# Blocks of 256 destinations, and the third layer streamed over the blocks of the second product

## The chip, the cores and the metric

One core of a Trainium2 chip runs the whole program. The metric is device time in microseconds of one execution; the median of three runs is 14196.5 us before the change.

## What is computed

A graph of 12500 nodes and 412500 edges, sorted by destination, passes four layers. Each is `x = x + layer(relu(layernorm(x)))` on rows of 32 numbers. Only the third and the fourth concern this change:

```python
def _L2_gnn_ref(x, W, b, edge_src, edge_dst):        # third layer: mean of neighbours
    summed = segment_sum(x[edge_src], edge_dst)
    cnt = segment_sum(ones, edge_dst)
    neigh_mean = summed / maximum(cnt, 1.0)[:, None]
    return relu(concatenate([x, neigh_mean], axis=1) @ W + b)

def _L3_gnn_ref(x, edge_index, Wq, Wk, Wv, Wo):      # fourth layer: attention over the edges
    Q, K, V = x @ Wq, x @ Wk, x @ Wv
    scores = sum(Q[receiver] * K[sender], axis=1) * scale
    smax = segment_max(scores, receiver); alpha = exp(scores - smax[receiver])
    alpha = alpha / (segment_sum(alpha, receiver)[receiver] + 1e-06)
    return x + segment_sum(alpha[:, None] * V[sender], receiver) @ Wo
```

The first layer needs sums over the neighbours too, once in the direction of the edges and once against it.

## The kernel before

Nodes are padded to 12800, as 128 partitions by 100 (`NB`). The adjacency counts are built once as a dense table F of 12800 x 12800 numbers of two bytes, in blocks of `DB` = 320 destinations (`BW` = 160 windows of two). There are 40 blocks. Each is a row per partition of 100 x 320 numbers; even blocks lie in `F0`, odd ones in `F1`. The program is a row of stages with a barrier between them (`Phase`), and each names its tiles by two or three letters:

- `build_adjacency` (`ba`): VectorE compares keys with a line of numbers (`ba_hp` 2048 columns, `ba_hm` 3200), TensorE multiplies, and 16 windows at a time two evictions write `ba_blk`. ScalarE does those of a block but units 6 and 16 of 20 (`MINE`), which VectorE does. GpSimd scatters the degrees beside it (`EXD`), one indirect DMA after the other.
- `adjacency_product` (`d0`), the first product: F streams through five tiles of 10 rows while TensorE multiplies by the node rows, held as three parts of two bytes (`parts`, 96 columns); `DegreeSums` runs beside it (VectorE's comparisons, `JB` = 27 steps a group).
- `adjacency_transposed_product` (`tp`): TensorE transposes 128 x 128 pieces of F, VectorE and ScalarE evict them (`tp_flip`), and TensorE adds them up with 96 columns of `parts`. Two tiles of 640 destinations; each is filled by two DMAs of 320 beside each other.
- `product_pass` (`fp`): the second layer, not touched.
- `adjacency_product` again (`d2`), the second product: four tiles of 25 rows, `parts` as the stationary operand, 320 columns of F moving, the result copied to `Z`.
- `fold_parts` (`fh`) adds the three parts, `mean_layer` (`fm2`), `norm_relu` (`n3f`), `attention_inputs` (`qdf`, then stores of queries `QT` and of keys with values `KV`). `dense` does the small products, four columns of nodes at a time.
- `attention_pass` (`atf`): GpSimd gathers a row of `KV` per edge, 3224 indirect DMAs of 128 rows. `gather_rows` puts the 100 scatters of the queries to the first edge of each node (`EX`) between the gathers of the first round. The sync queue loads `ex` only when all of them have landed.

SP's queue carries the plain loads and stores, in program order; GpSimd's queue the indirect ones. Waits on semaphores set all other order.

Of the kernel before, what the change touches and what calls it, by code (L numbers as in the profile page):

```python
# [14 lines left out]
F32 = mybir.dt.float32  # L15
# [6 lines left out]
P = 128  # L22
# [34 lines left out]
BW = 160  # L57
# [4 lines left out]
JB = 27  # L62
# [747 lines left out]
class Starts:  # L810


    def __init__(self, m, ph, spread, rows, table, first):
        self.m, self.spread, self.rows, self.table, self.first = m, spread, rows, table, first
        self.put, self.got = ph.sem("put"), ph.sem("got")
# [5 lines left out]
    def scatter(self, pool, j):  # L821

        if j > 0:
            pool.wait_ge(self.put, 16 * j)
# [3 lines left out]
    def finish(self, pool):  # L828
        pool.wait_ge(self.put, 16 * NB)
        pool.wait_ge(self.got, 16)  # L830
# [883 lines left out]
def attention_pass(nc, m, a, name, *spread):  # L1714
# [3 lines left out]
    with Phase(nc, name) as ph:  # L1718
# [388 lines left out]
def build_adjacency(nc, m):  # L2107
# [4 lines left out]
    MINE = (6, 16)  # L2112
    with Phase(nc, "ba") as ph:
# [29 lines left out]
        def _(dve):  # L2143
# [4 lines left out]
            with dve.Fori(0, BLOCKS // 2) as i:  # L2148
                n.enter(i, 2)
                for b in range(2):  # L2150
                    at = bass.ds((i * 2 + b) * BW, BW)
# [79 lines left out]
def adjacency_product(nc, m, name, parts, width, Z, R=4, pieces=4, job=None):  # L2231
# [4 lines left out]
    with Phase(nc, name) as ph:  # L2236
# [37 lines left out]
        def _(act):  # L2274
            act.sem_inc(kept, 2)
            with act.Fori(0, BLOCKS // 2) as i:
                for b in range(2):
                    act.wait_ge(taken, i * (2 * pieces) + (b + 1) * pieces + R)
                    nc.scalar.copy(Z[0:width, bass.ds((i * 2 + b) * DB, DB)], ps[b][0:width, 0:DB]).then_inc(kept, 1)
# [8 lines left out]
def fold_matrix(nc, m):  # L2288


    with Phase(nc, "fm") as ph:
        dv = ph.sem("dv")
        block = ph.ctx.enter_context(nc.Block())

        @block.vector
        def _(dve):
            v = nc.vector
            link = linker(dve, dv, Steps())
            f, row = m["fold"], m["rowid"]
            link(v.tensor_tensor(f[:, 0:D], m["ident"][:, 0:D], m["ident"][:, D:2 * D], ALU.add))  # L2300
            link(v.tensor_tensor(f[:, 0:D], f[:, 0:D], m["ident"][:, 2 * D:3 * D], ALU.add))
            link(v.tensor_scalar(f[:, D:D + 1], row[:, :], float(3 * D), None, ALU.is_equal))


def fold_parts(nc, m, name, Z, width, finish, steps, first=0, last=D):


    W = last - first
    Q = 20
    with Phase(nc, name) as ph:  # L2310
        ps = [ph.ps(f"ps{b}", [P, Q, W] if W > 8 else [P, Q, 16]) for b in range(2)]
        dv, made, used = (ph.sem(k) for k in ("dv", "made", "used"))
        block = ph.ctx.enter_context(nc.Block())

        @block.tensor
        def _(pe):
            for g in range(NB // Q):
                if g >= 2:
                    pe.wait_ge(used, g - 1)
                for c in range(Q):  # L2320
                    j = g * Q + c
# [494 lines left out]
```

## Time and profile before

| | us |
|---|---|
| median of 3 runs (14194.12 to 14197.45) | 14196.54 |
| the profiled execution | 14233.85 |
| its span in the trace | 14232.1 |

| engine | busy us | share of the span |
|---|---|---|
| TensorE (PE) | 6025.5 | 42% |
| VectorE (DVE) | 8380.0 | 59% |
| ScalarE (ACT) | 3001.1 | 21% |
| GpSimd (POOL) | 6942.6 | 49% |

Shares over the whole span say little here, since the stages follow each other. PEld is TensorE's weight load, SPq the sync queue. "Idle before" is the time in which an engine had nothing under way ahead of an instruction, and the name behind the arrow is what ended it.

### The profile page before, as it was taken

The page shows a single profiled execution, that of the slowest core. Times are in us where ns is not written, and L with a number is a line of the kernel's source. Part 1 is how long each engine was busy: PE and PEld are TensorE (multiplying, and loading weights), DVE is VectorE, ACT ScalarE, POOL GpSimd, SP SyncE. Part 2 cuts the span into 40 slices and gives each one's busy share as a digit, 9 for nine tenths or more (in the row PEclk, how much of TensorE's full clock was granted, in tenths as well). Part 3 has the DMA queues.
Part 4 walks back from the last instruction along what each step waited for, and adds up shares of the span by engine and source line. Part 5 has one row for each costly group of instructions (what it writes and reads, how often), then busy time and mean ns, then how long its engine had stood idle before and what let it go on. Part 6 is the DMA issues. An engine that isn't in the chain of part 4 may idle for free. (4 is left out here: it accounts for less than half of the span.)

```text
span 14232.1 us, 145085 instructions
## 1 busy us (share of the span) xinstructions
PE 6025.5 (42%) x50009; PEld 4324.5 (30%) x50009; DVE 8380.0 (59%) x10647; ACT 3001.1 (21%) x3296; POOL 6942.6 (49%) x7014
## 2 busy tenths in 40 slices
PE   4355549988864555555555552772000000000000
PEld 3344437778862222222222221661000000000000
DVE  8899987744447999999999992001222222222222
ACT  0178750035541111111111110001111111111110
POOL 4121000000007777777777762003777777777775
PEclk9899989989987888888888886995555555555555
DMA  5155559979971111111111112990122222222221
GB/s 225 42 248 245 248 238 417 417 208 279 286 221 37 38 38 42 40 38 38 39 43 38 38 34 111 428 389 22 50 54 54 54 51 56 51 56 51 56 51 29
DMA packets 919581, 1814.93 MB, mean 128 GB/s; under 512 B 155188, under 2 KB 744658, under 8 KB 891346
## 3 DMA queue, kind: packets, MB, share of 16 engines
q1 hardware_dynamic: 676578, 1529.12, 29.4%
q0 software_dynamic: 224928, 175.95, 7.4%
q10 hardware_dynamic: 18000, 108.97, 1.9%
q8 instruction: 34, 0.56, 0.0%
q14 instruction: 41, 0.34, 0.0%
HBM read 1300.87 MB, written 512.64 MB: 127 GB/s over the span
## 5 line engine op out<-in xcount | busy, mean ns | idle before, releaser
L865 POOL DMA_INDIRECT fp_g<-HT,fp_ix x3224 | 3210.4, 996 | 3235.5 <-DMA fp_ix<-src 2222.4
L865 POOL DMA_INDIRECT atf_g<-KV,atf_ix x3224 | 3051.1, 946 | 1002.9 <-issue 983.4
L1492 PE MATMUL fp_psW<-fp_v,fp_hid 128*128 128x512 f32 x3224 | 1815.1, 646 | 1868.4 <-DVE fp_p L1562 1864.6
L1904 PE MATMUL acf_psT<-ident,acf_pad 128*128 128x128 f32 x3 | 0.9, 439 | 4231.4 <-DVE acf_pad L1865 4231.4
L1810 DVE TENSOR_TENSOR atf_prod<-atf_qo,atf_g 128x1664 f32<-128x1664 f32 x62 | 117.3, 1892 | 2018.9 <-DMA atf_g<-KV,atf_ix 2018.7
L2265 PE MATMUL d_ps<-d_tiles,parts 128*96 128x320 bf16 x8000 | 1175.2, 301 | 304.3 <-DMA d_tiles<-F 304.3
L1492 PEld LDWEIGHTS fp_psW<-fp_v,fp_hid 128*128 128x128 f32 x3224 | 583.8, 202 | 2325.0 <-issue 1722.6
L1904 PEld LDWEIGHTS acf_psT<-ident,acf_pad 128*128 128x128 f32 x3 | 0.5, 212 | 4232.6 <-DVE acf_pad L1865 4232.6
L2128 ACT CAST ba_blk<-ba_ps 128x1600 bf16<-128x1600 f32 x720 | 1058.8, 1570 | 399.0 <-PE ba_ps L2178 399.0
L2265 PEld LDWEIGHTS d_ps<-d_tiles,parts 128*96 128x96 bf16 x8000 | 942.9, 123 | 504.6 <-DMA d_tiles<-F 402.0
L1562 DVE TENSOR_TENSOR fp_p<-fp_psW,fp_vp 128x256 f32<-128x256 f32 x2418 | 1040.8, 486 | 0.0
L2178 PE MATMUL ba_ps<-ba_hm,ba_hp 128*128 128x200 bf16 x6400 | 752.0, 270 | 576.9 <-DVE ba_hm L2009 193.8
L1545 DVE TENSOR_REDUCE fp_pq<-fp_p 128x128 f32<-128x1024 f32 x806 | 974.3, 1209 | 0.0
L1441 ACT ACTIVATE fp_hid<-fp_psH,fp_c 128x256 f32<-128x256 f32 x806 | 373.7, 473 | 2647.2 <-PE fp_psH L1479 2647.2
L2453 DVE COPY tp_flip<-tp_tr 128x1024 bf16<-128x1024 bf16 x750 | 428.6, 599 | 642.9 <-PE tp_tr L2527 642.9
L2178 PEld LDWEIGHTS ba_ps<-ba_hm,ba_hp 128*128 128x128 bf16 x6400 | 573.6, 105 | 755.2 <-DVE ba_hm L2009 361.1
L2453 ACT COPY tp_flip<-tp_tr 128x1024 bf16<-128x1024 bf16 x750 | 628.6, 872 | 559.9 <-PE tp_tr L2527 559.7
L2009 DVE TENSOR_TENSOR ba_hm<-ba_line,ba_pairs 128x3200 bf16<-128x3200 bf16 x400 | 726.6, 1816 | 0.0
L2527 PE MATMUL tp_tr<-tp_identb,tp_tiles 128*128 128x128 bf16 x10000 | 653.9, 222 | 105.9 <-DMA tp_tiles<-F 87.9
L1806 DVE TENSOR_TENSOR_SCAN atf_qo<-atf_same,atf_qm 128x848 f32<-128x848 f32 x124 | 232.2, 1918 | 753.7 <-ACT atf_qm L1773 753.7
L1494 PE MATMUL fp_psW<-fp_b2p,fp_ones 128*128 128x512 bf16 x1612 | 638.4, 396 | 0.0
L2527 PEld LDWEIGHTS tp_tr<-tp_identb,tp_tiles 128*128 128x128 bf16 x10000 | 583.5, 99 | 125.7 <-issue 82.9
(365 smaller groups left out, 10367.5 us busy)
## 6 DMA issues: line engine op xcount, KB each, us to landing
F<-ba_blk SPq DMA_DIRECT2D x40, 8000.0 KB, 20.7
d_tiles<-F SPq DMA_DIRECT2D x400, 800.0 KB, 8.1
tp_tiles<-F SPq DMA_DIRECT2D x200, 1600.0 KB, 11.0
d_tiles<-F SPq DMA_DIRECT2D x160, 2000.0 KB, 15.4
SC<-atf_rows ACTq DMA_DIRECT2D x62, 884.0 KB
EX<-hw_zero SPq DMA_DIRECT2D x64, 806.0 KB
fp_ef<-in_efT SPq DMA_DIRECT2D x62, 832.0 KB, 4.6
fp_g<-HT,fp_ix POOLq DMA_INDIRECT x3224
```

Of the source, the lines that this page charges most:

```text
L865: pool.indirect_dma_start(out=g[:, b, c, :], out_offset=None, in_=table, in_offset=bass.IndirectOffsetOnAxis(ap=ix[:, b, c:c + 1], axis=0) ...
L1441: nc.scalar.activation(hid[:, lb % 2, :], psH[lb % 2][:, 0:2 * P], ACT.Relu, bias=c1[:, 0:1]).then_inc(relued, 1)
L1492: nc.tensor.matmul(two, hid[:, k, h * P:(h + 1) * P], v2[:, :, :].rearrange("p r w -> p (r w)"), start=True, stop=False)
L1494: last = nc.tensor.matmul(two, ones[:, :], b2p[:, :, :].rearrange("p r w -> p (r w)"), start=False, stop=True)
L1545: v.tensor_reduce(pq[:, :, c:c + Q, :], p2[:, k, :, :, :].rearrange("p x r (o j) -> p x (r o) j", o=MUL), AX, ALU.add).then_inc(summed, 1)
L1562: last = v.tensor_tensor(p2[:, k, 1 + x, :, :].rearrange("p r (o j) -> p r o j", o=MUL), psW[k][:, :, 192:256].rearrange("p r (o j) -> p r ...
L2009: return v.tensor_tensor(to.rearrange("p k (w o) -> p k w o", o=2), line[:, None, 0:width].rearrange("p k (w o) -> p k w o", o=2).to_broad ...
L2128: return copy(blk[:, b, :, d0:d0 + UNIT * WD].rearrange("p s (w d) -> p w s d", d=WD), ps[j % 2][:, :, 0:LEN].rearrange("p w (s d) -> p w ...
L2178: last = nc.tensor.matmul(ps[u][:, w, 0:LEN], hp[:, g % 2, s, :], hm[:, g % 2, s, :], start=True, stop=True)
L2265: last = nc.tensor.matmul(ps[b][0:width, 0:DB], parts[:, s, 0:width], tiles[:, r % R, k, :], start=(s == 0), stop=(s == NB - 1))
L2453: copy(flip[:, c % 2, first * P:(first + size) * P], tr[u][:, 0:size * P]).then_inc(kept[u], 1)
L2527: last = nc.tensor.transpose(tr[u][:, t * P:(t + 1) * P], tiles[:, b, first + t, ch * P:(ch + 1) * P], identb[:, :])
```

## The change

1. Blocks have 256 destinations (`BW` = 128): 50 blocks for 40, F has the same size. `JB` is 22, `MINE` only unit 6 of the now 16. The first 25 blocks lie in `F0`, the others in `F1`.
2. The transposed product loads one block per tile into five tiles.
3. The second product is replaced by `mean_stream` (`ms`). It streams F in pieces of 10 rows through ten tiles. A piece of F is now the stationary operand, 128 x 128, with the 96 columns of `parts` moving. So the sums lie by node and not by feature. After each block VectorE adds the three parts and goes through the mean layer, the norm, and queries, keys and values for these 256 nodes, with four small products that TensorE does between the pieces of the next block. `Z`, `fold_matrix` and `fold_parts` are gone.
4. GpSimd scatters the queries of a block to `EX` in that stage. The attention pass has no scatters left and `ex` is loaded at once.

```diff
-BW = 160
+BW = 128
-JB = 27
+JB = 22
...
@@ class Starts, scatter
+        if self.scattered:
+            return
...
@@ attention_pass, sync
-            sp.wait_ge(starts.put, 16 * NB)
+            if not starts.scattered:
+                sp.wait_ge(starts.put, 16 * NB)
...
@@ build_adjacency
-    MINE = (6, 16)
+    MINE = (6,)
...
+def mean_stream(nc, m, a, parts):
+    W, R, PIECES, QW = 3 * D, 10, 10, 3 * D
+    CH, PIECE, HALF = DB // P, NB // 10, BLOCKS // 2
...
+        @block.sync
+            sp.wait_ge(zeroed, 4)
+            for c in range(CH):
+                for k in range(2):
+                    sp.dma_start(w[TWO * k + D * c:TWO * k + D * c + D, c, :], a["Ws"][D * k:D * k + D, :]).then_inc(loaded, 16)
+                for k, key in enumerate(("Wq", "Wk", "Wv")):
+                    sp.dma_start(wq[D * c:D * c + D, c, k * D:(k + 1) * D], a[key]).then_inc(loaded, 16)
+            sp.dma_start(bias[:, :], a["bs"].to_broadcast([P, D])).then_inc(loaded, 16)
+            with sp.Fori(0, HALF) as i:
+                for b in range(2):
+                    for r in range(PIECES):
+                        sp.wait_ge(taken, i * STEP + b * PIECES + r + 1)
+                        sp.dma_start(tiles[:, r, :, :], m[f"F{b}"][bass.ds(i, 1), :, r * PIECE:(r + 1) * PIECE, :]
+                                     .rearrange("o p s d -> p (o s) d")).then_inc(landed[r], 16)
+            sp.wait_ge(put, BLOCKS)
+            sp.dma_start(m["QT"].rearrange("(p j) f -> p j f", p=P), m["agg"][:, :, :]).then_inc(kept, 16)
...
+        @block.gpsimd
+            for n in range(BLOCKS):
+                pool.wait_ge(put, n + 1)
+                for c in range(CH):
+                    j = (n // 2 + n % 2 * HALF) * CH + c
+                    if n or c:
+                        pool.wait_ge(begun, 16 * (n * CH + c))
+                    pool.indirect_dma_start(out=m["EX"], out_offset=bass.IndirectOffsetOnAxis(ap=m["ixStart"][:, j:j + 1], axis=0),
+                                            in_=m["agg"][:, j, :], in_offset=None).then_inc(begun, 16)
...
+        @block.tensor
+            tail = {1: turn, 3: mix, 6: turn_new, 8: ask}
+            def pair(i, b, first):
+                pe.wait_ge(folded, i * 2 + b + 1)
+                mm(acc[b][:, 0:CH * W], zb[:, 0:P], zb[:, 0:CH * W], start=True, stop=False)
+                for r in range(PIECES):
+                    pe.wait_ge(landed[r], i * 32 + (b * 16 + 16))
+                    for k in range(PIECE):
+                        for c in range(CH):
+                            last = mm(acc[b][:, c * W:(c + 1) * W], tiles[:, r, k, c * P:(c + 1) * P], parts[:, r * PIECE + k, 0:W],
+                                      start=False, stop=False)
+                    last.then_inc(taken, 1)
+                    if r in tail and not (first and b == 0):
+                        tail[r](i * 2 + b)
...
@@ adjacency_transposed_product
-        tiles = ph.sb("tiles", [P, 2, SG, SB], BF16)
+        tiles = ph.sb("tiles", [P, R, SG, DB], BF16)
...
-                        for h in range(2):
-                            sp.dma_start(tiles[:, b, :, h * DB:(h + 1) * DB],
-                                         m[f"F{h}"][bass.ds(i * 2 + b, 1), :, g * SG:(g + 1) * SG, :]
+                            sp.dma_start(tiles[:, b, :, :], m[f"F{h}"][bass.ds(i * R + b, 1), :, g * SG:(g + 1) * SG, :]
...
@@ ordered_path
-                adjacency_product(nc, m, "d2", m["parts"], 3 * D, m["Z"])
-                fold_parts(nc, m, "fh", m["Z"], 3 * D, lambda v, link, at, ps: link(v.tensor_copy(m["agg"][:, at, :], ps)), 1)
-            mean_layer(nc, m, a, "fm2")
-            attention_layer(nc, m, a, out, "f")
+                mean_stream(nc, m, a, m["parts"])
+            attention_rest(nc, m, a, out, "f", True)
```

Three places of the order show it. On GpSimd before the change, at the first round of the attention pass, a gather (`atf_g`) and a scatter (`EX`) alternate:

```order
L865 DMA atf_g<-KV,atf_ix 128x64
L826 DMA EX<-agg,ixStart 412800x32
L865 DMA atf_g<-KV,atf_ix 128x64
L826 DMA EX<-agg,ixStart 412800x32
L865 DMA atf_g<-KV,atf_ix 128x64
L826 DMA EX<-agg,ixStart 412800x32
```

On GpSimd after the change, from the end of `mean_stream` into the attention pass:

```order
L2349 DMA EX<-agg,ixStart 412800x32 x100
L107 UNCONDITIONAL_BRANCH
L108 ISA
L1765 UNCONDITIONAL_BRANCH
L818 DMA first<-QT,dst 128x32
L868 DMA atf_g<-KV,atf_ix 128x64 x104
```

The hundred scatters now stand in the stage before, and 104 gathers follow each other. On TensorE after the change, one block of `mean_stream` in its loop (`psX` and `psH` are transposes, `psO` the mean layer's product, `psQ` queries, keys and values):

```order
L2381 MATMUL ms_acc<-ms_zb 128x192
L2383 ISA
L2386 MATMUL ms_acc<-parts,ms_tiles 128x96 x40
L2363 REGISTER_ALU
L2364 MATMUL ms_psX<-ident,ms_xm 128x128
L2386 MATMUL ms_acc<-parts,ms_tiles 128x96 x40
L2368 MATMUL ms_psO<-ms_w,ms_xT 128x64
L2386 MATMUL ms_acc<-parts,ms_tiles 128x96 x60
L2372 MATMUL ms_psH<-ident,ms_h 128x128
L2386 MATMUL ms_acc<-parts,ms_tiles 128x96 x40
L2376 MATMUL ms_psQ<-ms_wq,ms_hT 128x192
L2386 MATMUL ms_acc<-parts,ms_tiles 128x96 x20
```

Each of the four small products, of the block before, stands behind its pieces of ten rows and waits there for VectorE or ScalarE, with all later products of the stream behind it. On the sync queue, the loads of the transposed product before (`tp_tiles`, two of 20 x 320 columns to a tile) and after (one of 5120 in a row):

```order
L2462 DMA tp_tiles<-F 128x20x320 x2
L2460 REGISTER_ALU
L2462 ISA
L2462 DMA tp_tiles<-F 128x20x320 x2
```

```order
L2595 DMA tp_tiles<-F 128x5120
L2594 REGISTER_ALU
L2595 ISA
L2595 DMA tp_tiles<-F 128x5120
```

What moved is the shape of each landing: one run per partition after, twenty before.

## Rows read from the trace of the kernel before

**Rows 1.** Stages: busy us (count) of PE, PEld, DVE, ACT, POOL; clock, DMA, GB/s

```profile
685.00:2012.00 1327.00, 751.96 (x6400) 573.60 (x6400) 1311.58 (x959) 1058.79 (x720) 176.90 (x100) 0.91 0.57 242
3007.00:4180.00 1173.00, 1038.35 (x20040) 1006.19 (x20040) 481.81 (x916) 628.64 (x750) 0.00 (x0) 0.97 1.04 280
10110.00:13900.00 3790.00, 0.00 (x0) 0.00 (x0) 1063.84 (x1122) 495.64 (x384) 2865.89 (x3031) 0.50 0.23 54
8815.00:9576.00 761.00, 574.22 (x3975) 477.67 (x3975) 0.00 (x0) 16.46 (x39) 0.00 (x0) 1.00 1.00 427
2105.00:2890.00 785.00, 720.93 (x7200) 612.01 (x7200) 623.05 (x475) 16.46 (x39) 0.00 (x0) 1.00 1.01 416
104.00:238.00 134.00, 62.51 (x694) 56.84 (x695) 121.80 (x77) 0.00 (x0) 75.05 (x57) 1.00 1.01 410
```

**Rows 2.** Groups, attention pass: busy us, mean ns | idle before, its releasers

```profile
L865 POOL DMA_INDIRECT atf_g<-KV,atf_ix x3224 | 3051.1, 946 | 1002.9 <-issue 983.4 <-DVEq L1825 19.5
...
L1810 DVE TENSOR_TENSOR atf_prod<-atf_qo,atf_g 128x1664 f32<-128x1664 f32 x62 | 117.3, 1892 | 2018.9 <-DMA atf_g<-KV,atf_ix 2018.7
```

**Rows 3.** Groups of the build of F, columns as in 2

```profile
L2128 ACT CAST ba_blk<-ba_ps 128x1600 bf16<-128x1600 f32 x720 | 1058.8, 1570 | 399.0 <-PE ba_ps L2178 399.0
L2009 DVE TENSOR_TENSOR ba_hm<-ba_line,ba_pairs 128x3200 bf16<-128x3200 bf16 x400 | 726.6, 1816 | 0.0
L2009 DVE TENSOR_TENSOR ba_hp<-ba_line,ba_pairs 128x2048 bf16<-128x2048 bf16 x400 | 487.1, 1218 | 8.1
L2128 DVE CAST ba_blk<-ba_ps 128x1600 bf16<-128x1600 f32 x80 | 145.2, 1815 | 0.0
```

**Rows 4.** Waits of the transposed product: us in total, times, longest us

```profile
PE tp_tr L2527 <- DMA tp_tiles<-F: 87.9, 57, 12.7
```

**Rows 5.** Timeline, second product to attention pass: start us, us, instruction [idle before]

```profile
8806.88 754.10 SPq L2250 DMA_DIRECT2D d_tiles<-F  x160
...
9576.14 3.60 PE L2265 MATMUL d_ps<-d_tiles,parts 128*96 128x320 bf16 x25 [1.14 <-DMA d_tiles<-F]
9581.19 1.07 PE L2322 MATMUL fh_ps<-fold,Z 96*128 96x32 f32 x7 [1.46 <-PEq L109]
...
9629.34 3.58 SPq L1661 DMA_DIRECT2D fm2d_wb<-in_Ws  x8
...
9819.09 0.95 POOL L818 DMA_INDIRECT first<-QT,dst  x1 [1121.40 <-PEq L107]
```

**Rows 6.** Timeline of GpSimd, first round of the attention pass

```profile
9820.99 0.95 POOL L865 DMA_INDIRECT atf_g<-KV,atf_ix  x1 [0.96 <-issue]
...
10079.76 0.94 POOL L865 DMA_INDIRECT atf_g<-KV,atf_ix  x1 [0.30 <-issue]
...
10102.70 0.95 POOL L865 DMA_INDIRECT atf_g<-KV,atf_ix  x1 [19.50 <-DVEq L1825]
```

**Rows 7.** Timeline of TensorE in the transposed product

```profile
3022.19 3.65 PE L2527 MATMUL tp_tr<-tp_identb,tp_tiles 128*128 128x128 bf16 x40 [12.73 <-DMA tp_tiles<-F]
...
3103.12 1.28 PE L2527 MATMUL tp_tr<-tp_identb,tp_tiles 128*128 128x128 bf16 x20
3105.08 1.28 PE L2527 MATMUL tp_tr<-tp_identb,tp_tiles 128*128 128x128 bf16 x20
```

**Rows 8.** Group of a small operation of VectorE, columns as in 2

```profile
L1816 DVE TENSOR_TENSOR atf_dl<-atf_mx 128x52 f32<-128x52 f32 x62 | 14.7, 236 | 2.1
```

**Rows 9.** Timeline of the degree scatter beside a store of F

```profile
721.77 1.44 POOL L2138 DMA_INDIRECT EXD<-deg,ixStart  x1 [1.43 <-DMA EXD<-deg,ixStart]
731.62 1.94 POOL L2138 DMA_INDIRECT EXD<-deg,ixStart  x1 [8.41 <-DMA EXD<-deg,ixStart]
743.87 1.40 POOL L2138 DMA_INDIRECT EXD<-deg,ixStart  x1 [10.31 <-DMA EXD<-deg,ixStart]
746.69 1.44 POOL L2138 DMA_INDIRECT EXD<-deg,ixStart  x1 [1.43 <-DMA EXD<-deg,ixStart]
...
722.65 527.94 SPq L2201 DMA_DIRECT2D F<-ba_blk  x17
```

More of the change, by code:

```diff
@@ L828, in finish @@
     def finish(self, pool):
-        pool.wait_ge(self.put, 16 * NB)
+        if not self.scattered:
+            pool.wait_ge(self.put, 16 * NB)
         pool.wait_ge(self.got, 16)
@@ L2297, in _ @@
             v = nc.vector
[L2298 to L2321, printed above, removed]
-                    product = nc.tensor.matmul(ps[g % 2][:, c, 0:W], Z[0:width, j * P:(j + 1) * P], m["fold"][0:width, first:last],
-                                               start=True, stop=True)
-                product.then_inc(made, 1)
-        @block.vector
-        def _(dve):
-            v = nc.vector
-            link = linker(dve, dv, Steps())
-            for g in range(NB // Q):
-                dve.wait_ge(made, g + 1)
-                finish(v, link, slice(g * Q, (g + 1) * Q), ps[g % 2][:, :, 0:W])
-                dve.sem_inc(used, 1)
@@ new lines, in _ @@
+            n.leave(HALF)
+        @block.scalar
+        def _(act):
+            for b in range(2):
+                act.sem_inc(stored[b], 16)
+            with act.Fori(0, HALF) as i:
+                for b in range(2):
+                    at = bass.ds((i + b * HALF) * CH, CH)
+                    done = i * 2 + b + 1
+                    act.wait_ge(summed, done)
+                    nc.scalar.copy(xm[:, 0, :, :], m["H"][:, at, :]).then_inc(copied, 1)
+                    act.wait_ge(turned, done)
+                    nc.scalar.copy(xT[:, :], psX[:, 0:P]).then_inc(flat, 1)
+                    act.wait_ge(spread, done)
+                    nc.scalar.activation(dev[:, :], var[:, :], ACT.Sqrt).then_inc(rooted, 1)
+                    act.wait_ge(flipped, done)
+                    nc.scalar.copy(hT[:, :], psH[:, 0:P]).then_inc(even, 1)
+                    kat = bass.ds((i + b * HALF) * (CH * 2 * D), CH * 2 * D)
+                    act.wait_ge(put, done)
+                    act.dma_start(kvv[:, kat], kv[:, b, :, :].rearrange("p c f -> p (c f)")).then_inc(stored[b], 16)
+            for b in range(2):
+                act.wait_ge(stored[b], 16 * (HALF + 1))
@@ L2443, in adjacency_transposed_product @@
         kept = [ph.sem(f"kept{u}") for u in range(3)]
-        landed = [ph.sem(f"landed{b}") for b in range(2)]
+        landed = [ph.sem(f"landed{b}") for b in range(R)]
         block = ph.ctx.enter_context(nc.Block())
-        GROUPS, ROUND = NB // SG, SUPER // 2
-        PER = 2 * CH
+        GROUPS, ROUND = NB // SG, BLOCKS // R
+        PER = R * CH
         def evict(eng, copy, c, u, base):
@@ L2507, in _ @@
             mm = nc.tensor.matmul
-            pe.sem_inc(taken, 2)
+            pe.sem_inc(taken, R)
             pe.sem_inc(used, 2)
@@ L2718, in attention_layer, with attention_rest @@
     attention_inputs(nc, m, a, tag)
-    attention_pass(nc, m, a, "at" + tag, m["EX"], lambda j: m["agg"][:, j, :], m["QT"], m["first"])
+    attention_rest(nc, m, a, out, tag)
+def attention_rest(nc, m, a, out, tag, scattered=False):
+    attention_pass(nc, m, a, "at" + tag, m["EX"], lambda j: m["agg"][:, j, :], m["QT"], m["first"], scattered)
     attention_collect(nc, m, "ac" + tag)
```

132 lines of the change are left out of this document (112 added, 20 removed).

## Prediction

> **What bounds the kernel now.** I read the profile by stage first [rows 1], then the groups of instructions of the stages that the change touches [rows 2, 3], and the timeline where stages meet. No engine bounds the whole; each stage has its own limit, so each edit is priced in its own stage.
>
> - Build of the adjacency tables F: VectorE is busy 1311.6 of 1327 us [rows 1], and its comparison of 3200 columns has no idle time ahead of it [rows 3]. VectorE is the limit.
> - First product (2105 to 2890): the DMA share is 1.01 at 416 GB/s [rows 1]. It is bound by reading F, all 12800 x 12800 x 2 bytes = 327.7 MB.
> - Transposed product: the DMA share is 1.04, but only 280 GB/s come of it [rows 1]. TensorE is busy 1038 of 1173 us and waits 87.9 us for tiles in 57 waits [rows 4].
> - Second product: DMA share 1.00 at 427 GB/s, TensorE at full clock and busy three quarters of the time [rows 1].
> - Between its last tile and the first gather of the attention pass nothing overlaps: 9576.14 to 9820.99, 245 us [rows 5, 6].
> - Attention pass: GpSimd's gathers have a mean of 946 ns and 983.4 us of issue gaps over 3224 of them [rows 2], so 1.251 us each, and VectorE waits 2018.7 us for them. GpSimd is the limit, so everything else in its queue is paid in full.
>
> **The change, part by part.**
>
> *Build of F.* A block before is 10 groups of comparisons and 2 evictions on VectorE; after it is 8 groups and 1 eviction, with 50 blocks for 40. The groups stay 400. VectorE's evictions fall from 80 to 50. One is 1815 ns [rows 3], some 70 ns of which overlap its neighbours: VectorE's three groups alone sum to 1358.9 us against 1311.6 busy. Thirty fewer give 30 x 1.74 = -52 us; ten more rounds of copying keys and of the loop, with no row here, are taken at 0.5 us each from a small operation's 0.24 [rows 8] twice, +5. ScalarE gets 15 of 16 evictions per block at 1.57 us = 23.6 us, against VectorE's (1327 - 47)/50 = 25.6 us per block: it stays just below. Sum -47; bounds 0 (if ScalarE takes over as the limit) and -52.
>
> *First product.* It stays bound by reading F, but in rows of 5120 bytes instead of 6400. The windows of both products give the price of a row: 16000 bytes at 427 GB/s over 16 engines are 599.5 ns, 6400 bytes at 416 are 246.2 ns [rows 1]. So a row costs 10.6 ns and 0.0368 ns a byte. 5120 bytes are then 199 ns, 411.5 GB/s, 796 us for F instead of 788. Sum +9; bounds 0 and +20.
>
> *Transposed product.* The tiles were filled in halves of 320 columns beside each other, so the landing runs are 640 bytes: by the same price 34 ns, 300 GB/s, near the 280 measured. After, a tile is one block with runs of 20 x 256 x 2 = 10240 bytes: 423 GB/s, 775 us of transfers below 1038 us of TensorE. The waits for tiles go, but for a first one of about 4 us (1.3 MB instead of two times 1.6 MB). Late next is TensorE itself: its instructions are the same in number and shape (40 of them in 1.96 us, from one start of twenty transposes to the next [rows 7]). VectorE copies 250 small pieces for 100, with over half its time free there [rows 1]. Sum -84; bounds 0 and -90.
>
> *Second product, the mean layer, the norm, queries, keys and values.* All that lay between the last tile and the first gather goes, and this comes:
> 1. Eleven small loads that the sync queue issues before the first tile. Eight took 3.58 us [rows 5], so +5 and a start of 3: tiles flow from 8806.9 + 8.
> 2. The stream of F at 411.5 GB/s: 796 us instead of 769 to the last tile.
> 3. Traffic beside it: 12800 rows of EX and 6400 of KV. The attention pass has a DMA share of 0.23 of 3790 us for 3031 gathers of 128 rows [rows 1]. If all of it were gathers, a row would take 36 ns of an engine, and 19200 rows over 16 engines 43 us. Its large loads and stores take part of that share. Bounds 0 and 43, taken 26.
> 4. TensorE: per block 200 products with a tile as weights and 96 columns. These are the additions of the transposed product in shape: 49 ns each in the pace above, 9.8 us. With zeroing and four small products (1.5 us) 11.3 us against 16.4 us of transfers. Hidden.
> 5. The layer's chain per block: about 18 small VectorE operations at 0.24 us (64 columns; the row has 52) and four short ones of ScalarE, taken alike [rows 8]. About 8 us of latency in 16.4, and VectorE has nothing else to do. TensorE meets each result two or three pieces later (1.6 us a piece), ten pieces of buffer stand behind it. Hidden; it is paid once, after the last tile: +8.
> 6. The scatters. GpSimd issues one, waits till it has landed, then the next: two a block. Free of traffic a scatter's cycle is 2.9 us or less [rows 9]. Two must stay below 16.4 us, one below 8.2. While a block of F is stored the cycle is 9.9 and 12.3 us [rows 9]. That would not fit. But there a row is 64000 bytes, 2.4 us of an engine, so the scatter waits for three or four such rows; here a row is 0.2 us, and four of them are 0.8 us. While EX was zeroed (rows of 6448 bytes, DMA share 1.01 [rows 1]) GpSimd kept issuing gathers. I take a cycle of 4 us, 8 per block: hidden, bounds 2.9 and 12.3. Once, after the last block: two scatters and beside them the store of the queries, +6.
>
> The last tile is then at 8806.9 + 8 + 796 + 26 = 9637; with 14 of tail, 1.5 for the change of stage (9579.7 to 9581.2 [rows 5]) and 1.9 for the first fetch, the first gather is at 9654 instead of 9821: -167.
>
> A rule that speaks against point 4: on the Trainium skill's page "TensorE: Matmul & The Clock Gate", section "Back-to-back issue gap", a stream of weight loads and products of 128 columns runs at about 81 ns a product. By that rule, as an estimate, 200 would take 16.2 us, 17.7 with the small ones, and TensorE would bound the stream at 885 us. The row of this kernel shows 49 ns for the same pair of instructions, and the row decides.
>
> *First round of the attention pass.* 104 gathers and 100 scatters fill 9820.99 to 10102.70, with a wait of 19.5 us at the end because the queries' rows could only be loaded after the last scatter [rows 6]. After, it is 104 x 1.251 = 130 us; the first 52 are done at 65 us and their buffer is free some 12 us later, before GpSimd comes back to it. 281.7 - 130 = -151. What hides the scatters now is the stream; if that cover is gone they cost what point 6 says.
>
> **Sum.** -47 + 9 - 84 - 167 - 151 = -440. The profiled execution took 14233.85 us, so 13794; the median of the runs is 37 us lower, 14196.5, and the same difference gives 13757, rounded 13755. The runs lie within 4 us; 0.2% (28 us) is about what a measurement tells from no change.
>
> **Rivals.**
> - *The scatters set the pace of the stream* (cycle over 8.2 us). For it: the cycles of 9.9 us beside stores of F. Against it: the length of the rows there. At 9.9 us, 100 scatters take 990 us instead of 822: +168, about 13920; at 9 us +80, 13835. Chance 0.12.
> - *TensorE's weight loads stand bare in the stream.* The transposed product spent 1006.19 us on 20040 loads and 1038.35 on as many products [rows 1], 50 and 52 ns. One after the other they are 102 ns, 21.9 us a block with the small ones, 1095 us for 50: +273, about 14030. For it: the tile becomes the weights, 200 loads a block where the second product made 100 longer products. Against: in that same stage both fit into 49 ns a pair. Chance 0.02. The page's 81 ns above is a milder form of this mechanism; the estimate by it would be +63, 13820.
> - *The chain sets the pace*: TensorE, in order, makes the next block wait for VectorE or ScalarE. If 6 us a block stood bare on top of 11.3, a block would take 17.3: +45, about 13800. For it: four in-order waits a block; against: the slack above. Chance 0.05.
> - *A side gain is missing*: ScalarE becomes the limit of the build (+47), or the transposed product stays bound by transfers (+84). 13800 to 13840. Chance 0.07.
> - *Slower than before*: the scatters again, if each had a cycle above (822 + 440)/100 = 12.6 us. The longest cycle seen is 12.3 us. From 12.9 us on the kernel would be over 0.2% slower, 14225 and more. Chance 0.01.
> - The forecast, 13700 to 13800: 0.70. Below 13700, if the small traffic costs nothing and the layer's tail is short: 0.03.
>
> **The numbers.** The forecast's own range is 13700 to 13800. 13690 to 13860 takes in the missing side gains, the bare chain and the milder half of the scatters' case, and leaves out under 2 in 10. Faster by over 0.2%: 0.98; within 0.2%: 0.01; slower: 0.01.
>
> **What will show it.** The build's stage 47 us shorter with VectorE still above 97% busy. The transposed product without waits for tiles, near 1090 us. The new stage from its first tile to its last near 822 us with a DMA share near 1; scatters of GpSimd in pairs, each under 8 us from start to start, then a pause. The first gather some 850 us after the stage's first tile load, the first wait for EX in the attention pass gone. I would be wrong if GpSimd never pauses in the new stage, or if TensorE waits there for VectorE rather than for tiles.

## The result and the profile after

| | before | after |
|---|---|---|
| median of the runs | 14195.33 us (4) | 13732.72 us (4) |
| lowest to highest | 14190.87 to 14197.45 | 13729.16 to 13735.37 |
| profiled execution | 14233.85 | 13729.16 |

The ratio is 0.9675, with a 95% interval of 0.9663 to 0.9687: the medians lie 463 us apart, 3.3%. The forecast was 440 us less, 13755 us.

The stages of the changed kernel, in the columns of [rows 1]: build, first product, transposed product, the new stage that streams the third layer over the second product, and the attention pass.

```profile
685.00:1970.00 1285.00, 770.37 (x6400) 575.82 (x6400) 1263.87 (x950) 1098.77 (x750) 174.75 (x100) 0.90 0.59 250
2065.00:2845.00 780.00, 724.75 (x8187) 667.18 (x8185) 631.98 (x591) 18.06 (x49) 0.00 (x0) 1.00 1.02 414
2967.00:4036.00 1069.00, 1019.47 (x20039) 996.81 (x20040) 502.58 (x1056) 628.28 (x750) 0.00 (x0) 0.99 0.86 307
8660.00:9440.00 780.00, 549.29 (x10121) 463.92 (x10119) 198.65 (x924) 47.43 (x194) 91.98 (x96) 1.00 1.02 415
9700.00:13400.00 3700.00, 0.00 (x0) 0.00 (x0) 1027.00 (x1084) 479.13 (x371) 2796.70 (x2965) 0.50 0.22 54
```

The build is still VectorE's (1264 of 1285 us busy). The transposed product has lost its DMA share above 1, while it moves more bytes a second than before (307 GB/s for 280). The new stage is full of transfers at full TensorE clock, and TensorE is busy for 549 of its 780 us.

The waits of TensorE in the transposed product, then in the new stage (us in total, times, longest us):

```profile
PE tp_tr L2659 <- ACT tp_flip L2586: 19.8, 46, 0.4
...
PE tp_tr L2659 <- DMA tp_tiles<-F: 4.1, 1, 4.1
...
PE ms_acc L2386 <- DMA ms_tiles<-F: 237.6, 493, 2.1
```

The 57 waits for tiles [rows 4] are one. In the stream TensorE waits for tiles before nearly every piece, and for no other engine; only behind the last piece do the four small products wait for VectorE and ScalarE, once each and 5.4 us together.

The timeline around the new stage (start us, us, engine, instruction, idle time before it): its first load and tile, two blocks of scatters from its middle, and its end.

```profile
8635.07 0.79 SPq L2327 DMA_DIRECT2D ms_w<-in_Ws  x2
...
8640.40 9.39 SPq L2335 DMA_DIRECT2D ms_tiles<-F  x13
...
9046.17 0.96 POOL L2349 DMA_INDIRECT EX<-agg,ixStart  x1 [9.47 <-DVE ms_kv L2444]
9051.74 0.96 POOL L2349 DMA_INDIRECT EX<-agg,ixStart  x1 [4.61 <-DMA EX<-agg,ixStart]
...
9062.30 0.96 POOL L2349 DMA_INDIRECT EX<-agg,ixStart  x1 [9.61 <-DVE ms_kv L2444]
9067.85 0.96 POOL L2349 DMA_INDIRECT EX<-agg,ixStart  x1 [4.59 <-DMA EX<-agg,ixStart]
...
9446.06 1.02 PE L2386 MATMUL ms_acc<-parts,ms_tiles 128*128 128x96 bf16 x20
...
9455.47 0.33 SPq L2338 DMA_DIRECT2D QT<-agg  x1
...
9455.72 0.96 POOL L2349 DMA_INDIRECT EX<-agg,ixStart  x1 [5.37 <-DVE ms_kv L2444]
9461.56 0.96 POOL L2349 DMA_INDIRECT EX<-agg,ixStart  x1 [4.88 <-DMA EX<-agg,ixStart]
9473.58 0.97 POOL L818 DMA_INDIRECT first<-QT,dst  x1 [11.06 <-PEq L107]
9475.56 0.96 POOL L868 DMA_INDIRECT atf_g<-KV,atf_ix  x1 [1.01 <-issue]
```

Two scatters start 5.6 us apart, then GpSimd pauses 9.5 us for the next block: a block is 16.1 us. By the 5.6 us from start to landing the pair has done its work in some 11. Between the last piece on TensorE (9446.06) and the first gather (9475.56) lie 29.5 us, where [rows 5, 6] had 245.

In the attention pass the gathers' group now reads (columns of [rows 2]):

```profile
L868 POOL DMA_INDIRECT atf_g<-KV,atf_ix x3224 | 3042.1, 944 | 983.2 <-issue 983.2
```

The wait of 19.5 us at the first round's end [rows 6] is gone, and so are the scatters between the gathers: the round is 104 gathers of 1.25 us.

Stage by stage, from the two profiled executions. Each stage runs from the first load of its own to that of the next; the attention pass from its first to its last gather.

| stage | before | after | difference | forecast |
|---|---|---|---|---|
| start to first tile load of the first product | 2100.6 | 2056.6 | -44 | -47 |
| first product and what follows it | 906.8 | 910.1 | +3 | +9 |
| transposed product | 1178.6 | 1076.9 | -102 | -84 |
| second layer, not touched | 4620.9 | 4591.5 | -29 | 0 |
| second product's start to first gather | 1014.1 | 840.5 | -174 | -167 |
| attention, first to last gather | 4182.7 | 4023.3 | -159 | -151 |

The differences sum to -505, the difference of the two profiled executions. The profiled execution of the kernel before was 38.5 us above the median of its runs. Of the 29 us in the layer that the change leaves alone, and of 8 of the 159 us in the attention pass, the next section shows that they belong to that execution and not to the change; these 37 us are nearly all that the profile has over the medians.

### The profile page after: what moved, and what is told of

Read it like the earlier page. It is cut to its first block and busy times, and to the rows that moved or that the text cites. A ratio compares the mean times of both kernels' runs of the same rounds, so it can differ in the third digit from the quotient of the medians.

```text
span 13727.2 us, 163422 instructions
## 1 busy us (share of the span) xinstructions
PE 5893.7 (43%) x57044; PEld 4287.3 (31%) x57044; DVE 8510.5 (62%) x11740; ACT 3038.4 (22%) x3370; POOL 6915.7 (50%) x7014
## 5 line engine op out<-in xcount | busy, mean ns | idle before, releaser
L868 POOL DMA_INDIRECT atf_g<-KV,atf_ix x3224 | 3042.1, 944 | 983.2 <-issue 983.2
L2132 ACT CAST ba_blk<-ba_ps 128x1600 bf16<-128x1600 f32 x750 | 1098.8, 1561 | 319.0 <-PE ba_ps L2182 316.1
L2269 PE MATMUL d_ps<-d_tiles,parts 128*96 128x256 bf16 x5000 | 611.7, 274 | 60.3 <-DMA d_tiles<-F 60.3
L2386 PE MATMUL ms_acc<-parts,ms_tiles 128*128 128x96 bf16 x10000 | 514.4, 207 | 238.0 <-DMA ms_tiles<-F 237.6
L1482 PEld LDWEIGHTS fp_psH<-fp_ef,fp_v 128*128 128x128 f32 x3224 | 496.6, 198 | 380.0 <-issue 265.4
```

What stands on the lines that cost most here:

```text
L868: pool.indirect_dma_start(out=g[:, b, c, :], out_offset=None, in_=table, in_offset=bass.IndirectOffsetOnAxis(ap=ix[:, b, c:c + 1], axis=0) ...
L2132: return copy(blk[:, b, :, d0:d0 + UNIT * WD].rearrange("p s (w d) -> p w s d", d=WD), ps[j % 2][:, :, 0:LEN].rearrange("p w (s d) -> p w ...
L2269: last = nc.tensor.matmul(ps[b][0:width, 0:DB], parts[:, s, 0:width], tiles[:, r % R, k, :], start=(s == 0), stop=(s == NB - 1))
L2386: last = mm(acc[b][:, c * W:(c + 1) * W], tiles[:, r, k, c * P:(c + 1) * P], parts[:, r * PIECE + k, 0:W], start=False, stop=False)
```

## Experiments

All ratios are to the kernel before, measured beside it, whose medians were 14193 to 14250 us; one thousandth of the time is 14 us. A difference of runs is worked out from the ratios where no medians are named.

**Blocks only.** The new blocks with the old second product, third layer and scatters.

```diff
-                mean_stream(nc, m, a, m["parts"])
-            attention_rest(nc, m, a, out, "f", True)
+                adjacency_product(nc, m, "d2", m["parts"], 3 * D, m["Z"])
...
+            mean_layer(nc, m, a, "fm2")
+            attention_layer(nc, m, a, out, "f")
```

> Blocks of 256 in the build, the first product and the transposed product, but the second product, the third layer and the scatters as in the kernel before. The prediction's terms for the blocks are -47 (build), +9 (first product), -84 (transposed product) and about +6 to -2 for the second product with the new tiles, so 120 us under the kernel before. By the traces of the two kernels these stages gave -44, +3.4 and -102, so 142 us under. Rival: the gain of the blocks is only there because the third layer no longer follows, for example because the fold came back as a wait; then less than 60 us.

Measured: 14112.75 us, ratio 0.9904 (0.9888 to 0.9921), 137 us under the kernel before. The first load of the second layer came at 4043.7 us, as in the changed kernel (4043.6) and 142 us ahead of the kernel before (4186.0). The blocks and the third layer's stream are separate gains, 137 and some 325 us.

**Scatters back.** The stream without scatters, and the attention's first round with them as before.

```diff
-        @block.gpsimd
-        def _(pool):
-            for n in range(BLOCKS):
-                pool.wait_ge(put, n + 1)
...
-            attention_rest(nc, m, a, out, "f", True)
+            attention_rest(nc, m, a, out, "f")
```

> The changed kernel with its 100 scatters moved back into the attention's first round; queries, keys and values are still streamed. Theory: the first round pays its old price of 151 us, and the last scatter's way of about 11 us between the last piece and the first gather goes, so 140 us over the changed kernel, and the stream's block period stays 16.0 us because the scatters were beside it. Rival: the scatters slow the stream's loads; then the period falls too, towards the 15.4 us that ten tiles take without side traffic, and the kernel is only 80 to 110 us over the changed one.

Measured: 13918.45 us, ratio 0.9763 (0.9747 to 0.9780): 0.0088 above the changed kernel's, 125 us with an uncertainty of some 30. The traces say where. From the stream's first tile load to the last gather 5003.7 us stand against 4858.5, +145: first to last gather +160, the way from the last piece on TensorE to the first fetch 15.9 us for 26.7, and the stream's tile loads, first to last, 786.9 us for 790.7. The stream's window and the end of the stage:

```profile
8710.00:9480.00 770.00, 545.91 (x10035) 461.55 (x10036) 196.39 (x912) 47.04 (x192) 0.00 (x0) 1.00 1.02 415
```

```profile
9504.86 0.33 SPq L2338 DMA_DIRECT2D QT<-agg  x1
```

It moves 415 GB/s with the scatters and without them. So 100 scatters cost the stream 4 us, not the larger part of 26 that the forecast gave to traffic beside it. Of the 160 us 8 belong to this profiled execution, as shown under the changed kernel again: the scatters cost the first round 152 us, and moving them is worth some 137 us in all, within the uncertainty of the 125. The rival that they slow the loads falls.

**Scatters twice.** Each scatter issued a second time, every one waiting for the one before.

```diff
+                    for k in range(2):
-                        if n or c:
-                            pool.wait_ge(begun, 16 * (n * CH + c))
+                        if n or c or k:
+                            pool.wait_ge(begun, 16 * (2 * (n * CH + c) + k))
...
```

> The changed kernel with each of its 100 scatters in the stream issued twice, each waiting for the one before. The stream's 50 blocks take 16.0 us each and a pair of scatters 11.1 us of it, by the cycle of 5.57 us from one start to the next. Theory that the scatters' own pace bounds the stream once they outgrow a block: four cycles are 22.3 us a block, 1114 us for the stream in place of 806 us, so 310 to 330 us slower than the changed kernel, with TensorE's wait for tiles turned into nothing and GpSimd never pausing. Since the transfers then run 30% emptier, a cycle may fall towards the 2.9 us of the attention's round before, four of them to 11.6 us; the two effects meet where the stream is again just bound by its tiles. Rival, by that: 0 to 40 us slower. If the stream does not wait for the scatters at all, the backlog of 6 us a block comes after it: again 310 us, or 150 us if the cycle there is 2.9 us.

Measured: 13876.12 us, ratio 0.9776 (0.9761 to 0.9791), 143 us over the changed kernel. The last reading came true, with its lower number. The stream itself did not wait (tile loads first to last 791.4 us); 63 of 200 scatters were left when it ended. GpSimd in the stream and behind it (busy us and count, clock, DMA share, GB/s), and two scatters of the second part:

```profile
8655.00:9454.00 799.00, 131.25 (x137) 1.00 1.02 414
9454.00:9620.00 166.00, 60.31 (x63) 0.51 0.06 17
```

```profile
9508.60 0.96 POOL L2350 DMA_INDIRECT EX<-agg,ixStart  x1 [1.41 <-DMA EX<-agg,ixStart]
9510.96 0.96 POOL L2350 DMA_INDIRECT EX<-agg,ixStart  x1 [1.41 <-DMA EX<-agg,ixStart]
```

A scatter's cycle is 5.6 us while rows of F fill the queues and 2.4 us when they don't. Nothing in the stream waits for the scatters, so a cycle above 8 us would not have stretched the blocks, as the rival in the prediction had it, but left a backlog. Worked out from these rows: at 9.9 us a scatter some 22 of 100 would be left after 800 us, and at 2.4 us each cost 53 us, not 168.

**Long runs.** The kernel before, its transposed product's tile landed as one run a partition.

```diff
-        tiles = ph.sb("tiles", [P, 2, SG, SB], BF16)
+        tiles = ph.sb("tiles", [P, 2, SG * SB], BF16)
-                            sp.dma_start(tiles[:, b, :, h * DB:(h + 1) * DB],
+                            sp.dma_start(tiles[:, b, h * SG * DB:(h + 1) * SG * DB].rearrange("p (s d) -> p s d", d=DB),
...
```

> The kernel before with one edit: a tile of the transposed product lands as one contiguous run for each partition (5120 B in place of forty runs of 128 B), and the transposes read it at other places. The number of tiles, blocks, transposes and products is as before; the values that meet in the product are other ones, so the second layer's numbers are not the reference's. Theory that the run's length set the stage: the stage falls from 1179 us to about 1080 to 1095 us and the kernel by 84 to 100 us. Rival, that the deeper buffer or the half number of transfers did it: no change, within 10 us.

The text on record has the runs wrong: the edit makes one run of 12800 bytes out of twenty of 640. The expectation in time does not hang on it. Measured: 14163.28 us, ratio 0.9934 (0.9917 to 0.9950), 94 us less (87 by the medians); the stage took 1085.4 us for 1178.6, 93 less. The whole stage as a window, and TensorE's waits for tiles in it:

```profile
3007.00:4087.00 1080.00, 1021.56 (x20040) 997.58 (x20038) 482.13 (x916) 628.61 (x750) 0.00 (x0) 0.98 0.77 304
```

```profile
PE tp_tr L2527 <- DMA tp_tiles<-F: 9.5, 3, 8.9
```

The run's length is the cause: the number of tiles, the blocks and the buffer stayed. Of the 93 us, 78 are waits for tiles (87.9 [rows 4] to 9.5). The rest is TensorE itself: its 20040 products are 1021.56 us busy where they were 1038.35, and the mean granted clock is 0.98 for 0.97 [rows 1]. The changed kernel has 1019.47 and 0.99. So the short pauses for tiles cost their own length and some 17 us in which TensorE takes longer over the same work; that the lower clock is the whole of these 17 us is argued from the two figures together, not shown apart. Another 8.5 us lie between this kernel and the changed one, 5 of them a sooner first tile (1.3 MB instead of two times 1.6 MB).

**Short runs.** The changed kernel with each such tile landed in two transfers of 128 columns.

```diff
-                            sp.dma_start(tiles[:, b, :, :], m[f"F{h}"][bass.ds(i * R + b, 1), :, g * SG:(g + 1) * SG, :]
+                            for c in range(CH):
+                                sp.dma_start(tiles[:, b, :, c * P:(c + 1) * P],
+                                             m[f"F{h}"][bass.ds(i * R + b, 1), :, g * SG:(g + 1) * SG, c * P:(c + 1) * P]
...
```

> The changed kernel with one edit: each tile of its transposed product is landed by two transfers of 128 columns each (runs of 256 B in place of runs of 512 B); the same bytes, tiles and buffers. By the prediction's row price, 10.6 ns and 0.0368 ns a byte for one engine, a row of 256 B takes 20.0 ns, which is 205 GB/s for 16 engines: the 328 MB take 1600 us and the kernel is 520 us slower than the changed one. The kernel before moved runs of 128 B inside rows that left HBM as 5120 B and needed only 1179 us, so the price may hang on the row as it leaves HBM rather than as it lands: then the loss is 0 to 100 us.

Here too a number on record is wrong: the runs were 10240 bytes and are 256. Measured: 14239.6 us, ratio 0.9997 (0.9987 to 1.0007), 457 us over the changed kernel: one edit to the shape of a transfer took back the whole gain. The stage took 1525.2 us for 1076.9, +448. A window of it, and its wait for tiles:

```profile
3010.00:4000.00 990.00, 740.98 (x13136) 706.18 (x13137) 331.73 (x697) 412.21 (x492) 0.00 (x0) 0.94 1.28 217
```

```profile
PE tp_tr L2661 <- DMA tp_tiles<-F: 339.9, 224, 6.4
```

217 GB/s over 16 engines are 18.9 ns for a row of 256 bytes; the price worked out from rows of 6400 and 16000 bytes said 20.0. It holds for short rows within 6%. The edit cuts the runs to 256 bytes where they leave F as well as where they land, so by itself it does not say which side counts. The kernel before does: there a partition's 12800 bytes leave F as one run and land in twenty of 640, and 280 GB/s [rows 1] are 36.6 ns for each of the twenty, where the price says 34.2. With the same reads landed as one run (long runs) the waits were gone. So the run as it lies in the tile sets the price; a short run on the side of F alone was not tried.

**The changed kernel again**, beside the next three.

> The changed kernel unchanged, as the measure for the three kernels that run beside it and for the runs of its second layer. If the 29 us by which the profiled second layer of the kernel before was longer than the changed kernel's come from the run and not from the change, the second layer's first to last gather takes 4190 to 4255 us here, as in the four kernels profiled since, and the ratio to the kernel before stays at 0.967 to 0.969.

Measured: ratio 0.9679 (0.9664 to 0.9694), median 13787.01, from 13735.05 to 13799.02. The profiled execution was the fastest of these (13735.05), and the second layer's gathers took 4196.5 us in it from first to last. I had expected 4190 to 4255 us. Over all profiles of the study, whose second layer is the same code, the lengths fall into two groups: 4194 to 4197 us in six, 4223 (the kernel before) to 4256 us in eight. The waits of GpSimd in a long one, that of the kernel with pieces of twenty rows below:

```profile
POOL fp_g L868 <- issue: 975.1, 3195, 0.6
POOL fp_g L868 <- DVEq L1586: 77.8, 28, 3.0
```

The changed kernel's own profile has no such second line, and 996.4 us in the first. With it the layer is 57 us longer. The attention pass follows the same two groups. Where the second layer was long, each gather is 2 to 3 ns longer there too, as in the kernel with short runs (the changed kernel's line reads 3042.1, 944):

```profile
L868 POOL DMA_INDIRECT atf_g<-KV,atf_ix x3224 | 3049.9, 946 | 983.7 <-issue 983.7
```

From first to last gather the pass takes 4031 to 4032 us in the four kernels of the long group that have the changed attention pass, and 4023 to 4024 us in the six of the short one. The four that still scatter in the first round are all in the long group and take 4183 us. What decides between the groups is open. But it comes and goes with the same code, so the 29 us of the second layer and 8 of the 159 us of the attention pass are no gain of the change: the kernel before was in the long group in its profiled execution.

**VectorE's evictions in the build**, in every second block alone, and none. ScalarE takes the rest.

```diff
-    MINE = (6,)
+    MINE = ((6,), ())
...
```

The kernel without such evictions has `((), ())`.

> The changed kernel's build, with VectorE evicting one sixteenth of the columns only in every second block (in the changed kernel in every block) and ScalarE the rest. VectorE was busy for 1264 us of 1285 there and its 50 evictions took 1.8 us each; 25 of them less is 45 us less work, and ScalarE then has 15.5 evictions of 1.56 us a block, 24.2 us, against VectorE's 24.8 us. Theory that VectorE paces the build: 25 to 45 us faster than the changed kernel. Rival that ScalarE's evictions and the store of a block are as tight: within 10 us of it.

> The changed kernel's build with every eviction on ScalarE: VectorE's work falls by 90 us, ScalarE's rises to 16 evictions of 1.56 us a block, 25.0 us and with its waits up to 25.7 us, what a block takes in the changed kernel. Theory that VectorE paces: ScalarE becomes the bound, and of the 90 us 0 to 35 are gained. Rival that the waits around each eviction on ScalarE add up: 10 to 40 us slower.

Measured: 13740.73 us, ratio 0.9646 (0.9631 to 0.9661), and 13682.62 us, 0.9598 (0.9582 to 0.9613): 46 and 104 us under the changed kernel's 13787.01 beside them. By the traces the first product's first load comes at 2010.3 and 1958.2 us for 2056.0: -46 and -98. VectorE set the build's pace, and ScalarE had room for every eviction. The window of the second from 1000 to 1900 us, and ScalarE's group there (busy us, mean ns | idle before):

```profile
1000.00:1900.00 900.00, 507.21 (x4696) 377.50 (x4696) 859.04 (x661) 851.97 (x589) 236.56 (x56) 0.97 0.67 279
```

```profile
L2132 ACT CAST ba_blk<-ba_ps 128x1600 bf16<-128x1600 f32 x589 | 853.4, 1600 | 18.7 <-PE ba_ps L2182 14.5 <-DMA F<-ba_blk 4.2
```

My bound of 35 us came from the mean of one eviction, 1.56 us. Back to back they overlap: 853.4 us busy for 589 are 1.45 us each, 23.2 us a block. A block now takes 24.4 us, and both engines are 95% busy.

**Twenty rows a piece** in the second product.

```diff
-    W, R, PIECES, QW = 3 * D, 10, 10, 3 * D
-    CH, PIECE, HALF = DB // P, NB // 10, BLOCKS // 2
+    W, R, PIECES, QW = 3 * D, 5, 5, 3 * D
+    CH, PIECE, HALF = DB // P, NB // 5, BLOCKS // 2
...
-            tail = {1: turn, 3: mix, 6: turn_new, 8: ask}
+            tail = {0: turn, 1: mix, 3: turn_new, 4: ask}
```

> The changed kernel with the second product's tiles loaded as five pieces of twenty rows a block in place of ten of ten, in a buffer of the same bytes: each row that a transfer moves has 10240 B in place of 5120 B, and the chain behind a block starts at another piece. Theory that the stream is set by the transfers and each row costs 10.6 ns beside its bytes: 415 GB/s become 424 and the 806 us of the stream 786 us, so 15 to 22 us faster than the changed kernel. Rival that the coarser pieces cost TensorE a wait at the end of a block or the deeper transfer leaves gaps: no gain, or up to 20 us slower.

Measured: 13781.98 us, ratio 0.9670 (0.9654 to 0.9686), by runs 5 us under the changed kernel, within the intervals; its profiled second layer was a long one (4254 us). The stream itself, first tile load to last piece, took 789.1 us for 806.4 in the changed kernel beside it:

```profile
8800.00:9350.00 550.00, 366.23 (x7315) 333.13 (x7316) 141.67 (x665) 34.32 (x140) 67.33 (x70) 1.00 1.01 424
```

424 GB/s, where the row price has 423 for 10240 bytes. The runs alone do not tell this gain from none; the combination below adds it to a larger one.

**The chain early.** TensorE comes to the four steps of the block before one to five pieces sooner.

```diff
-    tail = {1: turn, 3: mix, 6: turn_new, 8: ask}
+    tail = {0: turn, 1: mix, 2: turn_new, 3: ask}
```

> The changed kernel with the four steps of TensorE that belong to the block before put behind pieces 0, 1, 2 and 3 of a block in place of 1, 3, 6 and 8, so that TensorE comes to each about 1.6 to 3 us earlier, before VectorE and ScalarE have its input. Theory that the tiles set the stream and ten of them lie in the buffer: TensorE waits for the chain by 1 to 3 us a block and makes it up from landed tiles, no change within 5 us. Rival that TensorE's order is part of the price: each block pays 1 to 3 us, 50 to 150 us slower.

Measured: 13731.69 us, ratio 0.9675 (0.9662 to 0.9688), the changed kernel's. The stream took 806.8 us, 50 blocks as before. Waits of TensorE from 8660 to 9440 us:

```profile
PE ms_acc L2386 <- DMA ms_tiles<-F: 111.8, 230, 0.9
PE ms_psH L2372 <- DVE ms_h L2437: 94.5, 49, 2.0
```

It now waits for VectorE in every block, always at this step, and half of its waits for tiles are gone (230.4 us in 485 in the changed kernel): the pieces landed meanwhile. Waits of up to 2 us a block for the chain cost nothing while ten pieces stand behind them; the 6 us of the prediction's rival were not reached.

**The combination**: no evictions on VectorE, pieces of twenty rows in the second product and in the first.

> The changed kernel with three edits: every eviction of the build on ScalarE, the second product's tiles as five pieces of twenty rows, and the first product's tiles likewise. By the runs of the first two alone the build gives 98 us and the stream 19 us by the trace; the first product moves the same 328 MB at 414 GB/s, so rows of 10240 B give it 15 to 20 us as well unless TensorE, busy for 646 of 695 us there, is as tight. So 130 us under the changed kernel, 115 us if the first product gives nothing.

Measured: 13598.86 us (13598.33 to 13601.46), ratio 0.9582 (0.9569 to 0.9595), 134 us under the changed kernel by their medians beside a kernel before of 14193 and 14195 us. First product and stream, both at 424 GB/s:

```profile
2000.00:2700.00 700.00, 648.18 (x7526) 623.40 (x7524) 581.31 (x543) 16.55 (x45) 0.00 (x0) 1.00 1.01 424
8700.00:9300.00 600.00, 399.44 (x7979) 363.22 (x7978) 154.79 (x722) 37.41 (x153) 72.88 (x76) 1.00 1.01 424
```

By the traces the build gave 96 us, the first product 18 (892.5 us for 910.1), the stream 17, which is 131. This is the fastest kernel of the study, 4.2% under the one before.

**Queries early.** The combination, with all but the last two blocks' queries stored ahead of the end.

```diff
-            sp.wait_ge(put, BLOCKS)
-            sp.dma_start(m["QT"].rearrange("(p j) f -> p j f", p=P), m["agg"][:, :, :]).then_inc(kept, 16)
+            for at, n in ((0, BLOCKS - 2), (HALF * CH, BLOCKS - 2), (LAST, BLOCKS), (HALF * CH + LAST, BLOCKS)):
...
```

> The kernel of the run before (combined) with one more edit: of the 1.6 MB of queries 96 of 100 rows a partition are stored once 48 of the 50 blocks are done, and only the last four rows behind the last block. Theory that the tail of 26.7 us from the last piece to the first fetch is long because the last two scatters and the whole store of the queries share the transfers (without scatters it was 15.9 us): the last scatters come back to a cycle of 3 us each and the tail falls by 6 to 12 us, to 15 to 20 us; the kernel is 6 to 12 us under the one before, at the edge of what runs can tell. Rival that the last scatter's own landing is the length: the tail stays at 25 to 28 us.

Measured: 13600.03 us, ratio 0.9581, no change. The last two scatters came closer together, but what followed did not move:

```profile
9330.29 0.96 POOL L2352 DMA_INDIRECT EX<-agg,ixStart  x1 [5.08 <-DVE ms_kv L2447]
9332.68 0.96 POOL L2352 DMA_INDIRECT EX<-agg,ixStart  x1 [1.42 <-DMA EX<-agg,ixStart]
9344.67 0.97 POOL L818 DMA_INDIRECT first<-QT,dst  x1 [11.04 <-PEq L107]
```

Both readings on record failed in part: the scatters' cycle fell from 5.8 to 2.4 us, as the first had it, and the 11 us behind the last one stayed, as the rival had it. From the last piece to the first fetch it is 24.5 us for the 27.6 of the combination: 3 us less, where the first had 6 to 12 and the rival none. The transfers of the changed kernel from 9455 to 9475 us, 0.5 us a slice, show what those are not:

```profile
DMA  0099999999310000100000000000000000000139
GB/s 0 0 410 410 410 426 426 426 426 400 84 24 0 0 0 0 33 0 0 0 0 0 0 0 0 0 0 0 0 0 0 0 0 0 0 0 0 25 51 137
```

The queries' store is through at 9461, the last scatter's rows move at 9463, and then nothing moves for 10 us. Without scatters in the stage (scatters back) the fetch came 7.3 us after the query store's issue (9504.86 to 9512.2). So a stage that ends on GpSimd's scatters pays some 10 us between their landing and the next stage. Why is open; no run here takes it apart.

## Why the prediction was right, and where it was not

- *Build, -47.* Measured -44, and -39 to -48 in the seven later profiles that share its build. VectorE stayed the limit. That ScalarE sat "just below" at 23.6 us a block took the mean length of one eviction, 1.57 us, for its pace. The same row [rows 3] has 1058.8 us busy for 720, 1.47 us each and 22.1 a block. That hid a further gain of 98 us.
- *First product, +9.* Measured +3 to +6, at 414 GB/s for the 411.5 worked out.
- *Transposed product, -84, bounds 0 and -90.* The mechanism was right, by both experiments on runs. The size failed, beyond its bound: -102. "The waits for tiles go, but for a first one of about 4 us" was exact (87.9 us to 4.1, -84). What the term lacked is that TensorE also gets through its work sooner without them: the same 20040 products took 19 us less, at a mean granted clock of 0.99 for 0.97.
- *Stream, 822 us to its last piece.* Measured 805.7. The 26 us for traffic beside the tiles was mis-sized: 100 scatters cost 4 us, and F at 415 GB/s takes 790.
- *Scatters, cycle 4 us.* Measured 5.6, within the bounds 2.9 and 12.3, hidden. What the prediction said of a cycle above 8.2 was wrong in kind: nothing in the stream waits for GpSimd.
- *Chain, hidden, +8 at the end.* From the last piece to the issue of the queries' store 9.4 us. Right, and it stays hidden when TensorE meets it early.
- *Tail, 8 + 6 + 1.5 + 1.9.* 29.5 us for 17.4: the last two scatters and the 11 us behind them were put down as 6. This and the stream's 16 us cancel nearly; that -167 met -174 so closely is luck.
- *The pace of TensorE.* A piece of twenty products takes 1.02 us at full clock, 51 ns each with its weight load, and a piece comes every 1.6 us; the row's 49 ns held within 2 ns. The Trainium skill's page "TensorE: Matmul & The Clock Gate", section "Back-to-back issue gap", has 81 ns for products of 128 columns; by it, as an estimate, the stream would have been bound by TensorE at 885 us, and the trace does not agree.
- *First round, -151.* Measured -152 for its 104 gathers. The other 8 us of the pass are 3120 gathers, each 2 to 3 ns shorter, and belong to the profiled execution of the kernel before.

The total came within 23 us, -440 against -463 by the medians. The stages give -467 without the untouched layer and the 8 us of the gathers. The gain was larger than forecast in the transposed product (18 us), in the first product (6) and in the stream with its start (19), and smaller in the tail (12) and the build (3). Neither sign of being wrong came: GpSimd pauses in every block of the new stage, and TensorE waits there for tiles.

## What to carry to other kernels

Price a transfer by the run as it lands in the tile, from two rows of your own profile: here 10.6 ns and 0.0368 ns a byte predicted 256-byte runs within 6%, 640-byte ones within 7% and 10240-byte ones within 1%. A queue that nobody waits for may be slow beside a saturating stream; what it leaves unfinished is paid afterwards, at the free pace. And where an engine does the same instruction back to back, divide its busy time by the count: the mean length of one overstates its load.

## What the runs showed of the hardware that was not expected

- A scatter of 128 rows has a cycle of 5.6 us beside rows of 5120 bytes, and of 2.4 us without them; beside rows of 64000 bytes it had 9.9 and 12.3 [rows 9].
- A stage whose last work is a scatter of GpSimd handed over 10.0 to 11.1 us after that instruction's end in all nine kernels that have such a stage, in the changed kernel most of it with idle transfers.
- In the transposed product the mean granted clock was lower where TensorE paused more for tiles: 0.97 with 57 pauses, 1.3 us in the mean [rows 4] but for the first; 0.94 with 224 of 1.5 us; 0.98 and 0.99 with three and one. The number of pauses alone does not do it: in the stream 485 of 0.5 us left it at 1.00.
- Copies of 1600 columns by ScalarE, 1.60 us each, follow each other every 1.45 us.
- While TensorE waits for VectorE rather than for tiles (chain early) its mean granted clock falls to 0.93 in the stream, which had 1.00, and the stage was no longer for it:

```profile
8700.00:9300.00 600.00, 441.55 (x7816) 396.40 (x7814) 151.74 (x706) 36.25 (x148) 71.81 (x75) 0.93 1.02 415
```
